# Rope attention in a six-layer decoder: another order of the work within a head's slot

## The chip, the cores and the metric

The kernel runs on one core of a Trainium2 chip, written by hand for its five engines: TensorE (PE in the profile), VectorE (DVE), ScalarE (ACT), GpSimd (POOL) and SyncE (SP, which issues DMAs). The metric is the device time of one execution in microseconds; lower is better.

## What is computed

Six sublayers run one after the other over 4 sequences of 512 tokens with 512 features, each followed by a residual addition and a layer norm: a causal attention, a cross attention, a quantised feed-forward block, the rope attention, a routed expert block and a 4-bit feed-forward block. The change lies in the fourth, the rope attention:

```
q, k, v = x Wq + bq, x Wk + bk, x Wv + bv        # 16 heads of 32 features
q, k = rope(q), rope(k)                          # x1 cos - x2 sin, x1 sin + x2 cos
scores = q k^T / sqrt(32), keys 52..383 masked   # 180 of 512 keys are kept
out = softmax(scores) v
x = layernorm(x + out Wo + bo)
```

## The kernel before

Each sublayer is a block in which every engine has its own program; they meet at semaphores. The function `attention` is shared by the three attention sublayers and takes a dictionary `prepare` with the work that makes a unit's queries and keys. A unit is half the heads (8) of one sequence, so the rope attention has 8 units. It is a pipeline over steps 0 to 9: in step s the engines prepare unit s (project, rotate, split, store to DRAM, reload stacked), take the row maxima of unit s - 1, and take the softmax and its product with v of unit s - 2. A step has 8 slots, one for each head of the units at work. All three run together in steps 2 to 7. Steps 8 and 9 have no preparation any more, and step 9 no maxima.

All numbers are held as two half-precision parts, so a product takes three matmuls for each of its terms. The exponential of a tile is computed twice by ACT from PSUM, into a full-precision tile `p_exp` and a half-precision tile `p_hi` (line 875); the low part `p_lo` is their difference, taken by POOL for the first key tile (line 1004) and by DVE for the second (line 914). The 180 kept keys are two key tiles of 90.

In what follows a half is four slots of a step, A, B, C and D, since two projected tiles are made in four slots: A projects a q tile (12 matmuls of 512 columns), C a k tile (12 of 180 columns), and B and D finish the tile of the slot before them. Heads 0 to 3 of a step are the first half, 4 to 7 the second.

In one slot each engine does, in this order:

- PE: scores of the softmax head's first key tile (line 774), the first two of four row-score blocks for the maxima (line 809; two blocks share a bank), in A and C the projection (line 1040, helper `product`), in some slots transposes of a finished output (line 1133) or half of an output projection's matmuls (line 1140), then scores of the second key tile (line 774), the other two row-score blocks (line 809), the second half of the output matmuls, and the product of the previous head's softmax with v (line 795).
- ACT: two exponentials of the first key tile, then `prepare["scalar"]`, then two exponentials of the second. `scalar` copies the projected tile with its bias to `flat` in A and C (line 1897, which waits for the projection), and casts the rotated tile to its high part in B and D (line 1903, which waits for DVE's addition in line 1914).
- DVE: normalises the head before the previous one (lines 922, 926), the first maximum (line 934), in B and D the addition `rotated` (line 1914), the second maximum, `p_lo` of the second key tile (line 914), in A and C the shuffle and the product with the sine (lines 1924, 1926), and work of the output projection and the layer norm in some slots.
- POOL: `p_lo` of the first key tile, then in A and C the product with the cosine (`by_cos`, line 1935, waits for `flat`), in B and D the low part of the rotated tile (line 1941, waits for the cast), and scatters of finished rows.
- SP, once a half: waits for the negated maxima, stores them as two extra rows of the q stack, then stores the prepared tile and reloads it stacked.

At the end of a half PE transposes the half's maxima (line 844) and DVE negates them (lines 968 and 971) before it frees the two row-score banks.

A head's two key tiles have a score bank each, the same two for every head. So PE's scores of a tile wait until ACT's second exponential of that tile is done for the head before. `p_exp`, `p_hi` and `p_lo` exist twice.

The order of the softmax head's two tiles within a slot comes from `tile_halves`, which for two tiles is (tile 0, tile 1); PE's `slot` and ACT's `slot` walk through it.

Of the kernel before, what the change touches and what calls it, by code (L numbers as in the profile page):

```python
# [24 lines left out]
def ds(start, size):  # L25
    return bass.ds(start, size)
# [642 lines left out]
def attention(core, cfg, q_stacks, k_stacks, v_hi, v_lo, v_at, prepare, finish, scratch, mask=None, mask_t=None,  # L669
# [13 lines left out]
    nc, HU, KT = core.nc, cfg.HU, cfg.n_kt  # L683
# [41 lines left out]
    preparing = lambda step: step < U and prepare["per_head"]  # L725
    halves = lambda n: (range(0, (n + 1) // 2), range((n + 1) // 2, n))
    tile_halves, group_halves = halves(KT), halves(NG)

    def exps_before(n, t):

        same = [k for k in range(KT) if k % n_s == t % n_s]
        earlier = [k for k in same if k < t]
        return (KT * n + earlier[-1] if earlier else KT * (n - 1) + same[-1]) + 1 + CREDIT_S

    def ring_use(u, h, half):


        return (HU * NG + 4) * u + h * NG + 2 * half

    def before(u, h, n=1):  # L740

        return (u - 1, h - n + HU) if isinstance(h, int) and h < n else (u, h - n)
# [4 lines left out]
    def half_of(i):  # L747
        return 0 if isinstance(i, int) and i < HALF // 2 else 1

    def pairs(engine, step, first, slot):  # L750

        if prepare["unrolled"]:
            for i in range(first, HU // 2):
                for j in range(2):
                    slot(step, i, j)
        else:
            with engine.Fori(first, HU // 2) as i:
                for j in range(2):
                    slot(step, i, j)

    with nc.Block() as block:
        @block.tensor
        def _(pe):
            def exp_scores(u, h, j, tiles):

                b = u % 2
                for t in tiles:
                    kn = cfg.key_tiles[t]
                    k0, q0 = sum(cfg.key_tiles[:t]), cfg.q_from[t]
                    bank = s_banks[t % n_s]  # L770
                    pe.wait_ge(exp_done, exps_before(HU * u + h, t))
                    for n, (qs, ks, rows) in enumerate(zip(q_stacks, k_stacks, cfg.rows)):
                        r = last_shift[1] if n == len(cfg.rows) - 1 else rows
                        last = nc.tensor.matmul(bank[0:kn, 0:BANK - q0], ks[b][0:r, ds(h * keys + k0, kn)],  # L774
                                                qs[b][0:r, ds(h * BANK + q0, BANK - q0)], start=(n == 0),
                                                stop=(n == len(cfg.rows) - 1 and not cfg.causal))
                    if cfg.causal:
                        last = nc.tensor.matmul(bank[0:kn, 0:P], core.ident16[:], mask_t[:], start=False, stop=True)
                    last.then_inc(scores_done, 1)
# [19 lines left out]
            def max_scores(u, h, n, groups):  # L799

                b = u % 2
                for g in groups:
                    qts = cfg.max_groups[g]
                    bank = ring[g % 2]
                    pe.wait_ge(ring_free, n + g + 1)
                    for i, qt in enumerate(qts):
                        w = extent(qt)
                        for m, (qs, ks, rows) in enumerate(zip(q_stacks, k_stacks, cfg.rows)):
                            last = nc.tensor.matmul(bank[:, i * keys:i * keys + w], qs[b][0:rows, ds(h * BANK + qt * P, P)],  # L809
                                                    ks[b][0:rows, ds(h * keys, w)], start=(m == 0),  # L810
                                                    stop=(m == len(cfg.rows) - 1 and not cfg.causal))
                        if cfg.causal:
                            last = nc.tensor.matmul(bank[:, w - P:w], core.ident16[:], mask[:], start=False, stop=True)
                    last.then_inc(ring_full, 1)

            def slot(step, i, j):

                h, half = 2 * i + j, half_of(i)
                m, c = step - 1, step - 2
                for part in range(2):  # L820
                    if on(c):
                        exp_scores(c, h, j, tile_halves[part])
                    if on(m):
                        max_scores(m, h, ring_use(m, h, half), group_halves[part])
                    if part == 0 and preparing(step):
                        prepare["tensor"](pe, step, i, j, HU * step + h, part_bank)
                    during("tensor_slot")(pe, step, h, part)
                if on(c) and not (c == 0 and isinstance(h, int) and h == 0):
                    values(*before(c, h), 1 - j)
# [33 lines left out]
        @block.scalar  # L863
        def _(act):
            act.sem_inc(exp_done, CREDIT_S)
            def exps(c, h, j, tiles):
                n = HU * c + h
                act.wait_ge(p_done, n + 1)
                act.wait_ge(first_done, n + 1)
                act.wait_ge(pv_done, n + 1)  # L870
                for t in tiles:
                    kn, w = cfg.key_tiles[t], BANK - cfg.q_from[t]
                    act.wait_ge(scores_done, KT * n + t + 1)
                    for dst, done in ((p_exp[j], full_done), (p_hi[j], exp_done)):
                        nc.scalar.activation(dst[0:kn, cfg.offset[t]:cfg.offset[t] + w], s_banks[t % n_s][0:kn, 0:w],  # L875
                                             ACT.Exp, scale=cfg.scale).then_inc(done, 1)

            def slot(step, i, j):
                h, half = 2 * i + j, half_of(i)
                if on(step - 2):  # L880
                    exps(step - 2, h, j, tile_halves[0])
                if preparing(step):
                    prepare["scalar"](act, step, i, j, HU * step + h, part_bank)
                if on(step - 2):
                    exps(step - 2, h, j, tile_halves[1])
                during("scalar_slot")(act, step, h)
                aside("scalar_slot")(act, step, i, j)

            for step in range(U + 2):
                aside("scalar")(act, step)  # L890
                for j in range(2):
                    slot(step, 0, j)
                if on(step - 3):
                    finish["scalar"](act, step - 3)
                aside("scalar_middle")(act, step)
                for j in range(2):
                    slot(step, 1, j)
                pairs(act, step, 2, slot)
            finish["scalar"](act, U - 1)
            aside("scalar_end")(act)  # L900
# [877 lines left out]
def rope_attention(core, a, scratch_hi, scratch_lo, sorted_x):  # L1778
# [11 lines left out]
    with ExitStack() as scope:  # L1790
# [68 lines left out]
        part = [sb("qk_part", 4 * S, F16) for _ in range(2)]  # L1859
# [30 lines left out]
        def scalar(act, u, i, order, n, bank):  # L1890
            tile, k = 4 * u + i, i % 2
            if order == 0:
                if tile >= 2:
                    act.wait_ge(swap_done, tile - 1)
                    act.wait_ge(cos_done, tile - 1)
                act.wait_ge(core.part_full, tile + 1)
                nc.scalar.activation(flat[k][:, 0:width(i)], bank[:, 0:width(i)], ACT.Identity,
                                     bias=bias_qk[:, u % 2 * 4 + i:u % 2 * 4 + i + 1]).then_inc(core.part_free, 1)
            else:
                if u >= 1:  # L1900
                    act.wait_ge(stored, 128 * (u - 1) + 64 * (i // 2 + 1))
                act.wait_ge(rotated_done, tile + 1)
                nc.scalar.copy(part[0][:, i * S:i * S + width(i)], rotated[k][:, 0:width(i)]).then_inc(hi_done, 1)
# [40 lines left out]
        def sync(sp, u, half):  # L1944
            sp.wait_ge(lo_done, 4 * u + 2 * (half + 1))
            parts_to_stacks(core, cfg, part, (scratch_hi, scratch_lo), stored, load, sp, u, half)

        attention(core, cfg, [q_stack], [k_stack], v_hi, v_lo,
                  lambda u, t, h: (u // 2 * 2 + t) * VT + (u % 2) * HU * (DH + 1) + h * (DH + 1),
                  dict(per_head=True, loads=6, parts=4, unrolled=True, tensor=tensor, scalar=scalar, vector=vector,  # L1950
                       vector_late=vector_late, gpsimd=gpsimd, sync=sync),
                  SpreadProjection(core, cfg, wo, ot, bias_o, core.psum[2]).parts(), scope, extra=SortRows(core, sorted_x, scope).hooks())


# [668 lines left out]
```

## Time and profile before

| | us |
|---|---|
| median of three runs | 2904.63 (2898.95 to 2910.19) |
| the profiled execution | 2899.34 |
| its span, first to last instruction | 2897.5 |
| PE busy in the span | 2260.1 (78%) |
| DVE busy | 1576.7 (54%) |
| ACT busy | 955.7 (33%) |
| POOL busy | 534.9 (18%) |

The shares are means over six sublayers with different limits. The rope attention's pipeline lies between about 1200 and 1590 us of the span. "Busy" is the time in which an engine executes; what lies between is waiting. A bracket at the end of a line of the timeline gives the idle time ahead of that instruction and the instruction of another engine that ended it. "DVEq", "PEq" and "SPq" are sequencers, "PEld" the load of weights on PE.

### The profile page before, as it was taken

The page shows a single profiled execution, that of the slowest core. Times are in us where ns is not written, and L with a number is a line of the kernel's source. Part 1 is how long each engine was busy: PE and PEld are TensorE (multiplying, and loading weights), DVE is VectorE, ACT ScalarE, POOL GpSimd, SP SyncE. Part 2 cuts the span into 40 slices and gives each one's busy share as a digit, 9 for nine tenths or more (in the row PEclk, how much of TensorE's full clock was granted, in tenths as well). Part 3 has the DMA queues.
Part 4 walks back from the last instruction along what each step waited for, and adds up shares of the span by engine and source line. Part 5 has one row for each costly group of instructions (what it writes and reads, how often), then busy time and mean ns, then how long its engine had stood idle before and what let it go on. Part 6 is the DMA issues. An engine that isn't in the chain of part 4 may idle for free. (4 is left out here: it accounts for less than half of the span.)

```text
span 2897.5 us, 44492 instructions
## 1 busy us (share of the span) xinstructions
PE 2260.1 (78%) x15813; PEld 1197.9 (41%) x15813; DVE 1576.7 (54%) x2873; ACT 955.7 (33%) x1810; POOL 534.9 (18%) x439
## 2 busy tenths in 40 slices
PE   4788887499508982667667596999999999999994
PEld 2455554055403442344444364444444444444441
DVE  4566665588657776466666264444444445444423
ACT  2356456166524552144445124111121111111110
POOL 2111342311103000133333131000010001100002
PEclk9799987599859995777777797999999999999997
DMA  4332340532043002011111401110101010100001
GB/s 105 107 99 71 92 132 31 138 67 45 1 174 116 0 0 70 31 50 38 53 46 36 175 2 37 51 44 0 43 0 43 0 43 0 43 0 0 0 0 58
DMA packets 113951, 147.97 MB, mean 51 GB/s; under 512 B 28176, under 2 KB 79504, under 8 KB 112272
## 3 DMA queue, kind: packets, MB, share of 16 engines
q1 hardware_dynamic: 101520, 125.08, 14.1%
q10 hardware_dynamic: 9216, 12.59, 1.5%
q0 software_dynamic: 3072, 8.41, 0.8%
q8 instruction: 88, 1.44, 0.2%
q14 instruction: 55, 0.45, 0.1%
HBM read 110.66 MB, written 35.05 MB: 50 GB/s over the span
## 5 line engine op out<-in xcount | busy, mean ns | idle before, releaser
L1040 PE MATMUL bank<-xt_hi,w 128*128 x2048 | 632.5, 386 | 43.2 <-POOL w L2513 38.2
L2439 DVE SCALAR_TENSOR_TENSOR inner<-bank,gelu 128x512 f32<-128x512 f32 x128 | 88.5, 691 | 595.3 <-PE bank L1040 595.3
L1040 PE MATMUL bank<-xt_lo,w 128*128 x1024 | 395.0, 386 | 0.0
L2376 PE MATMUL bank<-w,inner_part 128*128 128x512 f16 x1536 | 342.0, 379 | 0.0
L875 ACT ACTIVATE p_exp<-bank 128x512 f32<-128x512 f32 (+4 forms) x512 | 271.8, 531 | 193.3 <-PE bank L774 91.4
L1040 PEld LDWEIGHTS bank<-xt_hi,w 128*128 128x128 f16 x2048 | 203.3, 99 | 295.9 <-issue 62.2
L934 DVE TENSOR_REDUCE top<-bank 128x1 f32<-128x512 f32 (+5 forms) x512 | 263.3, 543 | 114.0 <-PE bank L809 107.0
L2406 ACT ACTIVATE gelu<-bank 128x512 f32<-128x512 f32 x128 | 76.4, 597 | 691.9 <-PE bank L1040 691.7
L1004 POOL TENSOR_TENSOR p_lo<-p_exp,p_hi 128x512 f16<-128x512 f32 (+1 forms) x160 | 189.8, 1186 | 560.4 <-ACT p_hi L875 491.8
L875 ACT ACTIVATE p_hi<-bank 128x512 f16<-128x512 f32 (+4 forms) x512 | 273.9, 536 | 0.0
L2513 POOL TENSOR_TENSOR w<-code,s_lo 128x768 f16 x56 | 100.3, 1813 | 844.9 <-DVE w L2483 844.9
L2376 PEld LDWEIGHTS bank<-w,inner_part 128*128 128x128 f16 x1536 | 150.1, 98 | 181.4
L914 DVE TENSOR_TENSOR p_lo<-p_exp,p_hi 128x768 f16<-128x768 f32 (+2 forms) x160 | 173.0, 1081 | 84.5 <-ACT p_hi L875 60.3
L809 PE MATMUL bank<-k_stack,q_stack 96*128 96x180 f16 (+4 forms) x512 | 122.2, 303 | 81.5 <-DVE top L934 41.8
L774 PE MATMUL bank<-q_stack,k_stack 98*90 98x512 f16 (+4 forms) x384 | 134.9, 383 | 44.3 <-ACT p_hi L875 39.5
L1040 PEld LDWEIGHTS bank<-xt_lo,w 128*128 128x128 f16 x1024 | 101.6, 99 | 124.1 <-issue 7.2
L795 PE MATMUL bank<-v_hi,p_hi 128*128 128x33 f16 (+1 forms) x1152 | 105.0, 182 | 11.2 <-DVE p_lo L914 10.6
L809 PEld LDWEIGHTS bank<-k_stack,q_stack 96*128 96x128 f16 x512 | 52.1, 109 | 136.3 <-DVE top L934 63.3
L795 PEld LDWEIGHTS bank<-v_hi,p_hi 128*128 128x128 f16 (+1 forms) x1152 | 96.0, 99 | 26.8 <-DVE p_lo L914 18.3
L795 PE MATMUL bank<-v_hi,p_lo 128*128 128x33 f16 (+1 forms) x1152 | 103.4, 181 | 0.0
L795 PE MATMUL bank<-v_lo,p_hi 128*128 128x33 f16 (+1 forms) x1152 | 103.4, 181 | 0.0
L2412 ACT CAST inner_part<-inner 128x512 f16<-128x512 f32 x128 | 78.4, 612 | 73.9 <-DVE inner L2439 73.9
(245 smaller groups left out, 4060.8 us busy)
## 6 DMA issues: line engine op xcount, KB each, us to landing
q_stack<-qk_parts_hi SPq DMA_DIRECT2D x64, 128.0 KB, 2.3
qk_parts_hi<-qk_part SPq DMA_DIRECT2D x48, 128.0 KB, 1.9
qk_parts_lo<-qk_part SPq DMA_DIRECT2D x48, 128.0 KB, 1.8
raw<-in_x_t SPq DMA_DIRECT2D x16, 256.0 KB, 4.6
k_stack<-qk_parts_hi SPq DMA_DIRECT2D x32, 128.0 KB, 3.0
q_stack<-qk_parts_lo SPq DMA_DIRECT2D x32, 128.0 KB, 2.6
x<-in_x SPq DMA_DIRECT2D x4, 1024.0 KB, 7.4
raw<-in_ctx ACTq DMA_DIRECT2D x16, 256.0 KB, 2.9
```

The lines of the kernel that those rows point to most:

```text
L774: last = nc.tensor.matmul(bank[0:kn, 0:BANK - q0], ks[b][0:r, ds(h * keys + k0, kn)], qs[b][0:r, ds(h * BANK + q0, BANK - q0)], start=(n = ...
L795: last = nc.tensor.matmul(out, pp[j][0:kn, at:at + P], vv[0:kn, ds(col, dv1)], start=(t == tiles[0] and m == 0), stop=(t == tiles[-1] and ...
L809: last = nc.tensor.matmul(bank[:, i * keys:i * keys + w], qs[b][0:rows, ds(h * BANK + qt * P, P)], ks[b][0:rows, ds(h * keys, w)], start=( ...
L875: nc.scalar.activation(dst[0:kn, cfg.offset[t]:cfg.offset[t] + w], s_banks[t % n_s][0:kn, 0:w], ACT.Exp, scale=cfg.scale).then_inc(done, 1)
L914: nc.vector.tensor_tensor(p_lo[j][0:kmax, BANK:], p_exp[j][0:kmax, BANK:], p_hi[j][0:kmax, BANK:], ALU.subtract).then_inc(p_done, 1)
L934: nc.vector.tensor_reduce(top[u % 2][:, ds(h * TB + qts[0], k)], ring[g % 2][:, 0:k * w].rearrange("p (q k) -> p q k", q=k), AX.X, ALU.max ...
L1004: nc.gpsimd.tensor_tensor(p_lo[j][0:kmax, 0:BANK], p_exp[j][0:kmax, 0:BANK], p_hi[j][0:kmax, 0:BANK], ALU.subtract).then_inc(first_done, 1)
L1040: last = nc.tensor.matmul(out, lhs(a, c), rhs(b, c), start=(c == 0 and n == 0), stop=(c == chunks - 1 and n == 2 and not more))
L2376: last = nc.tensor.matmul(core.psum[4 + t][:], part[p][n][:, t * P:(t + 1) * P], w[j][n % 2][q][:, (4 + n // 2) * GROUP:(5 + n // 2) * GROUP],
L2412: nc.scalar.copy(part[0][n][:], inner[n % 2][:]).then_inc(hi_done, 1)
L2439: nc.vector.scalar_tensor_tensor(inner[n % 2][:], core.psum[2 * (n % 2) + 1][:], H_SCALE / W_SCALE, gelu[n % 2][:], ALU.mult, ALU.mult).th ...
L2513: nc.gpsimd.tensor_tensor(w[j][e][1][:, at], values(e), s_lo[:], ALU.mult).then_inc(w_lo_done, 1)
```

## The change

With a new switch `scores_first`, which only the rope attention sets, both key tiles belong to the first part of a slot and none to the second. On PE a slot then begins with the scores of both key tiles, and row scores, projection and the rest follow. On ACT it begins with all four exponentials. ACT's part of the preparation is cut in two: the copy to `flat` stays in `scalar`, after the exponentials, and the cast moves to `scalar_late`, which comes behind it. The instructions and their waits are the same.

```
+    score_halves = (range(KT), ()) if prepare.get("scores_first") else tile_halves
...
                     if on(c):
-                        exp_scores(c, h, j, tile_halves[part])
+                        exp_scores(c, h, j, score_halves[part])
...
                 if on(step - 2):
-                    exps(step - 2, h, j, tile_halves[0])
+                    exps(step - 2, h, j, score_halves[0])
                 if preparing(step):
                     prepare["scalar"](act, step, i, j, HU * step + h, part_bank)
                 if on(step - 2):
-                    exps(step - 2, h, j, tile_halves[1])
+                    exps(step - 2, h, j, score_halves[1])
+                if preparing(step) and "scalar_late" in prepare:
+                    prepare["scalar_late"](act, step, i, j)
...
-            else:
+
+        def scalar_late(act, u, i, order):
+            tile, k = 4 * u + i, i % 2
+            if order == 1:
                 if u >= 1:
                     act.wait_ge(stored, 128 * (u - 1) + 64 * (i // 2 + 1))
                 act.wait_ge(rotated_done, tile + 1)
...
-                       vector_late=vector_late, gpsimd=gpsimd, sync=sync),
+                       scores_first=True, scalar_late=scalar_late, vector_late=vector_late, gpsimd=gpsimd, sync=sync),
```

## Rows read from the trace of the kernel before

**Rows 1.** stretches: length, busy of PE, PEld, DVE, ACT, POOL, clock, DMA share, GB/s

```profile
1305.80:1327.50 21.70, 15.85 (x149) 9.78 (x149) 12.65 (x32) 10.40 (x23) 8.07 (x8) 0.66 0.15 43
...
1555.00:1582.00 27.00, 17.95 (x238) 11.30 (x237) 17.93 (x45) 20.61 (x38) 13.01 (x11) 0.50 0.06 21
```

**Rows 2.** groups of instructions on DVE, 1242.8 to 1522.5: busy, mean, idle before, releasers

```profile
L934 DVE TENSOR_REDUCE top<-bank 128x2 f32<-128x360 f32 x96 | 49.6, 525 | 59.4 <-PE bank L809 59.3
L914 DVE TENSOR_TENSOR p_lo<-p_exp,p_hi 90x512 f16<-90x512 f32 x48 | 37.5, 781 | 38.2 <-ACT p_exp L875 20.7 <-ACT p_hi L875 16.5 <-issue 1.1
```

**Rows 3.** timeline of DVE, one half: start, duration, instruction, idle before it

```profile
1312.51 0.53 DVE L934 TENSOR_REDUCE top<-bank 128x2 f32<-128x360 f32 x1 [4.97 <-PE bank L809]
1313.95 0.90 DVE L914 TENSOR_TENSOR p_lo<-p_exp,p_hi 90x512 f16<-90x512 f32 x1 [0.90 <-ACT p_hi L875]
...
1317.38 0.68 DVE L1914 TENSOR_TENSOR rotated<-by_cos,by_sin 128x512 f32<-128x512 f32 x1
...
1319.84 0.78 DVE L914 TENSOR_TENSOR p_lo<-p_exp,p_hi 90x512 f16<-90x512 f32 x1 [1.33 <-ACT p_exp L875]
...
1320.95 1.00 DVE L934 TENSOR_REDUCE top<-bank 128x2 f32<-128x360 f32 x2
1322.37 0.69 DVE L914 TENSOR_TENSOR p_lo<-p_exp,p_hi 90x512 f16<-90x512 f32 x1 [0.41 <-ACT p_hi L875]
...
1326.92 0.69 DVE L914 TENSOR_TENSOR p_lo<-p_exp,p_hi 90x512 f16<-90x512 f32 x1 [1.05 <-ACT p_exp L875]
```

**Rows 4.** timeline of ACT in the same half

```profile
1312.21 0.69 ACT L1897 ACTIVATE flat<-bank,bias_qk 128x512 f32<-128x512 f32 x1 [5.90 <-PE bank L1040]
1312.80 0.58 ACT L875 ACTIVATE p_exp<-bank 90x512 f32<-90x512 f32 x1
1313.27 0.59 ACT L875 ACTIVATE p_hi<-bank 90x512 f16<-90x512 f32 x1
...
1318.15 0.62 ACT L1903 CAST qk_part<-rotated 128x512 f16<-128x512 f32 x1 [3.33 <-DVE rotated L1914]
1318.68 0.58 ACT L875 ACTIVATE p_exp<-bank 90x512 f32<-90x512 f32 x1
...
1321.20 0.59 ACT L875 ACTIVATE p_exp<-bank 90x512 f32<-90x512 f32 x1 [0.19 <-PE bank L774]
...
1325.52 0.34 ACT L1903 CAST qk_part<-rotated 128x180 f16<-128x180 f32 x1 [1.78 <-DVE rotated L1914]
```

**Rows 5.** timeline of PE in the same half

```profile
1311.88 0.44 PE L774 MATMUL bank<-q_stack,k_stack 98*90 98x512 f16 x1
1312.16 0.32 PE L809 MATMUL bank<-k_stack,q_stack 96*128 96x180 f16 x2
...
1317.52 0.48 PE L809 MATMUL bank<-k_stack,q_stack 96*128 96x180 f16 x2 [1.34 <-DVE top L934]
...
1320.45 0.64 PE L774 MATMUL bank<-q_stack,k_stack 98*90 98x512 f16 x1
1320.88 0.51 PE L809 MATMUL bank<-k_stack,q_stack 96*128 96x180 f16 x2
```

**Rows 6.** waits: p_lo in step 8, then in steps 8 and 9 together

```profile
DVE p_lo L914 <- ACT p_hi L875: 3.3, 6, 0.8
...
DVE p_lo L914 <- ACT p_hi L875: 11.3, 11, 3.4
```

**Rows 7.** waits of SP's queue, 1220 to 1600: total, times, longest

```profile
SPq L1026 <- DVE neg_lo L971: 229.1, 16, 18.2
```

**Rows 8.** line 1040 by halves: length, busy of PE, PEld, clock, DMA; and the sum

```profile
1305.80:1327.50 21.70, 7.34 (x24) 3.60 (x24) 0.66 0.15 43
...
1351.00:1375.10 24.10, 3.85 (x24) 2.10 (x24) 0.97 0.13 38
...
sum 279.70, PE 73.40 PEld 37.95; mean PE 6.12 PEld 3.16
```

**Rows 9.** timeline of POOL in the same half

```profile
1313.04 1.26 POOL L1935 TENSOR_TENSOR by_cos<-flat,cos 128x512 f32<-128x512 f32 x1 [5.50 <-ACT flat L1897]
```

## The prediction, made before the change was run

> **What bounds the kernel now.** The change touches the rope attention alone, so I read its stretch, and by halves of a step (four slots A, B, C, D; the names are those of the section on the kernel). The table by stretches comes first [rows 1]: in the half from 1305.8 to 1327.5 no engine is full. PE is busy for 15.85 us of 21.7, DVE for 12.65, ACT for 10.40, POOL for 8.07. So a chain of waits sets the pace, and the next view is who waits for whom. On DVE, over the twelve halves in which projection, row scores and exponentials all run (steps 2 to 7, 1242.8 to 1522.5, 279.7 us), there are only two large waits [rows 2]: the maxima wait 59.4 us for the row scores of PE, and the 48 subtractions p_lo wait 38.2 us for ACT. With few idle spells beside these, DVE's own order is nearly the clock of the stretch: what ends a wait on DVE shortens it, unless the next wait grows.
>
> The third view is DVE's own order in that half [rows 3], with ACT [rows 4] and PE [rows 5] laid beside it. In slot A the second maximum waits 4.97 us for the 12 q matmuls; then p_lo waits another 0.90. ACT shows why: it stands at the bias copy (flat) until 1312.21, since that waits for the projection, and only then come the exponentials of A's second key tile, though their scores need nothing of the projection. In slot B p_lo waits 1.33 us, because ACT stands at the cast of the rotated tile until 1318.15 (it waits for DVE's own addition at 1317.38) and runs B's second pair behind it. In slot C it waits 0.41: PE puts the second scores behind projection and transposes, at 1320.45, and ACT starts on them at 1321.20. In slot D it waits 1.05, behind the cast again. So ACT is not too slow, it is in the wrong place four times in a half: 3.69 us in this one, 38.2 in twelve.
>
> **The change part by part.** No instruction is added or removed; everything below is order, for the 64 slots in which exponentials run.
>
> First part, the wait of p_lo. Both pairs of exponentials now stand ahead of flat and cast. A: both pairs are done before ACT goes to wait for the projection, so the 0.90 goes. B: flat ends at about 1312.9 as before; four exponentials at 0.48 each (1312.80 to 1313.27 [rows 4]) end at about 1314.9, while p_lo would be reached at about 1317.1: the 1.33 goes. C: addition and cast of B come some 1.2 us earlier (A's gain), the cast ends at 1317.4, four exponentials end at 1319.2, p_lo comes up at 1320.1: the 0.41 goes. D: behind flat of C there is time again: the 1.05 goes. Gain 38.2 us if nothing grows in its place [rows 2].
>
> Second part, the second scores on PE. In A they stand between the last q matmul and the row scores for which DVE waits: 1311.88 to 1312.16, 0.28 us [rows 5], and 0.43 for the same step in slot C (1320.45 to 1320.88), which is the low one of the clock's two levels (1.2 and 2.4 GHz); at the high one it is half, 0.22. They move ahead, under DVE's end of the half. I take 0.25 x 12 = 3.0 us, bounds 2.6 to 5.2.
>
> Third part, what is late next. Slot C: before, the two maxima ran back to back from 1320.95, and the row scores came at 1320.88, so PE and DVE were level. DVE now comes 0.28 + 0.90 + 1.33 = 2.5 us earlier; PE's first row scores of C (1317.52, waiting for DVE's maximum) only by the 1.2 of slot A, and the second by 0.43 more, since the second scores leave the way. So 2.5 - 1.6 = 0.9 us comes back as a wait for PE. That holds where transposes stand in slot C and DVE has no layer norm work: four halves of twelve (both of step 3, the first of steps 4 and 6), 3.6 us; with about 0.3 in three slots D that have transposes or output projection ahead of the second row scores I take 4.6. Bounds: nothing, or 0.9 in all twelve, 10.8.
>
> Fourth part, steps 8 and 9, which have no projection. Step 8: p_lo waits 3.3 us for ACT [rows 6], of which I take all, and 0.5 for second scores that no longer stand behind output matmuls: 3.8. Step 9: 11.3 - 3.3 = 8.0 us of waits [rows 6], but there ACT is busy for 20.61 of 27.0 us [rows 1] and must work through its exponentials in any order; I take 1, bounds 0 and 8.
>
> What is moved and costs nothing: the cast and POOL's subtraction behind it (lo of the projected tile) feed the stores on SP. SP is not waiting for them: it stands at the negated maxima for 229.1 us, 16 times [rows 7], and has the stores behind that, so its cover is the wait for neg_lo. In slot D the cast started at 1325.52, as soon as DVE's addition was done, and will again. If the cover were gone, stores would be later by under 1 us, and their data are read a step later (279.7 / 6 = 47 us). The same order on POOL (p_lo of the first tile, then by_cos or lo) stays; its p_lo now waits for exponentials that come earlier. The Sqrt with its table loads stays at a slot's end, behind all four exponentials, as before. The second call for no tiles issues only waits, which ACT had before too. The two other attention stages don't set the switch and keep their order.
>
> An operation whose price may change: p_lo on DVE takes 0.90 us beside POOL's by_cos (1313.04 for 1.26) and 0.69 in slot D with POOL idle [rows 3, 9]; the mean of 48 is 0.781 [rows 2]. The new order shifts what runs beside what. All at 0.69 would be 4.4 us less, all at 0.90 5.7 us more; I take no change, nearest to the mean, and keep both ends.
> The Trainium skill (GPSIMD Engine Reference, Key points) says that GpSimd shares its SBUF interfaces with VectorE and contends with VectorE instructions that read two SBUF inputs, as p_lo does. These rows agree with it. It speaks against a change that moves VectorE's work into POOL's busy time, and by it the sum would move inside those same two ends.
>
> The sum: 38.2 + 3.0 - 4.6 + 3.8 + 1.0 = 41.4 us. The profiled execution took 2899.34 us (span 2897.5 and 1.84 around it), so 2857.9 in its terms. It lay 5.3 us under the median of the three runs, 2904.63, and for that median I forecast 2863. With all bounds on one side it would be 2863 - 4.6 - 4.4 - 2.2 - 7 = 2845 (no wait comes back, p_lo at 0.69, 5.2 for the second part, all of step 9); on the other 2863 + 6.2 + 5.7 + 0.4 + 1 = 2876.
>
> **The rivals.** (1) The waits stay in part: they turn into waits for PE's row scores in B and C of every half. For: four slots C were level already [rows 3, 5]. Against: most of DVE's wait for PE lies in A, behind the q matmuls. Of 41.4 us B's and C's share in twelve halves goes, 12 x 1.6 = 19, less the 4.6 already taken: gain 27, time 2878.
>
> (2) PE's clock rises. The 24 projection matmuls of a half are busy 7.34 us at a granted clock of 0.66 and 3.85 at 0.97 [rows 8]. The new order leaves PE less idle time ahead of the q matmuls and fills it with scores. All twelve halves take 73.40, so the ten others 6.57 in the mean. If these came to 3.85 too, and all of it lay on the path, each would shrink by 2.7 us: 27 more, time 2836. Against: the idle spell while PE waits for the last maximum of a half stays.
> The Trainium skill (TensorE: Matmul & The Clock Gate, What's actually happening) says that the throttled state is the default and activity releases it. The half at 0.97 has output matmuls in addition, which agrees; by that rule a denser stretch is this rival, not the sum.
>
> (3) The clock falls: the scores are bunched, and PE then waits longer in one piece. If all halves took 7.34 us: 12 x 7.34 - 73.4 = 15 us back, time 2878.
>
> (4) Slower: TensorE comes to wait for the exponentials. Both scores of a head now stand ahead of row scores and projection, and both wait until the previous head's exponentials have freed their banks. If ACT, held up at a cast, is late, everything behind on PE is late by up to four exponentials, 1.92 us a slot. In three slots of every half, 36 slots, that is 69 us: 2863 + 69 = 2932. It eats the gain from 41.4 / 1.92 = 22 slots on. Against: by the times worked out above B's exponentials end at 1314.9 and PE needs its banks for C at about 1315, ahead of row scores that wait until 1316.1 for DVE; C's end at 1319.2, and PE needs them at 1320.1. The slack is about 1 us, so it can't be ruled out.
>
> **How the numbers follow.** Forecast 0.57, rival 1 0.13, rival 2 0.18, rival 3 0.07, rival 4 0.05. The bounds give 2845 to 2876, rivals 2 and 3 stretch it to 2836 and 2878, and a bound beside them a little further; I give 2835 to 2886, which leaves out rival 4 and the far ends of 1 and 2. About 0.5% (14.5 us) can be told from no change: faster by more holds for the forecast, rivals 2 and 3 and most of 1, 0.88; within it, what is left of 1 and the mild form of 4, 0.07; slower 0.05.
>
> **What would show it.** p_lo's waits for ACT in steps 2 to 7 fall from 38.2 us to under 5; if not, the first part is wrong. The maxima's wait for PE stays within 55 to 65 us; well above, rival 1 or 3, well below, rival 2, to be told by the granted clock by halves and the time of the 24 matmuls. A wait of the scores for p_hi on PE that is larger than now is rival 4. SP's stores must still follow the negated maxima at once. The half worked through should shrink from 21.7 to about 18.6 us (0.28 + 3.69 - 0.9 less). The prediction is wrong above all if PE, not DVE, sets the pace once p_lo waits no more.

## The result and the profile after

The changed kernel takes 2860.58 us (median of four runs, 2858.3 to 2863.03) against 2907.41 for the kernel before (four runs, 2898.95 to 2914.62). The ratio is 0.9826, with a 95% interval of 0.9806 to 0.9847: 46.8 us less, where 41.4 were forecast. The time itself, forecast as 2863, is 2.4 us off; that it lies nearer than the gain is luck, since the kernel before took 2.8 us more here than the 2904.63 on which the forecast was set.

The profiled execution took 2860.7 us (span 2858.9). That is 38.6 us less span than before, but the sublayers ahead of the rope attention were 15.8 us slower in this profile: its projection began at 1210.0 us, at 1194.1 before, and in the ten profiles of this study it began anywhere from 1194.1 to 1213.2 though nothing ahead of it differs. From there to the first transposes of the next sublayer the time fell from 427.0 to 376.4 us. Of these 50.6 us, 42.0 lie in the twelve halves (279.8 to 237.7 from one negated maximum to the next), 3.2 in step 8 (32.5 to 29.3), 2.1 in step 9, and 3.3 in steps 0 and 1, where no exponentials run yet and the order is as it was (48.6 to 45.3; 48.9 in one of the later profiles, so this is not the change's).

The groups of DVE's instructions in the twelve halves answer to [rows 2]: busy time, mean in ns, idle time ahead and what ended it.

```profile
L937 DVE TENSOR_REDUCE top<-bank 128x2 f32<-128x360 f32 x96 | 49.6, 525 | 51.2 <-PE bank L810 51.2
L917 DVE TENSOR_TENSOR p_lo<-p_exp,p_hi 90x512 f16<-90x512 f32 x48 | 36.8, 767 | 2.6 <-issue 2.6
L1920 DVE TENSOR_TENSOR rotated<-by_cos,by_sin 128x512 f32<-128x512 f32 (+1 forms) x24 | 15.5, 647 | 0.0
...
L227 DVE TENSOR_SCALAR x<-x,norm_mean_var,norm_rstd 128x512 f32<-128x512 f32 x8 | 10.4, 1298 | 0.1
```

The wait of `p_lo` fell from 38.2 us to 2.6. The profile puts those 2.6 down to "issue", time in which the engine waited for nothing that the profile shows. They are six waits of 0.43 us, all in slot C, and by their times they are still for ACT, as shown below. The maxima's wait for PE did not take its place, it fell too, from 59.4 to 51.2.

The timeline of DVE in the half that the prediction worked through (1307.6 to 1324.3 now) answers to [rows 3]; ACT's, below it, to [rows 4]; PE's to [rows 5].

```profile
1312.83 0.53 DVE L937 TENSOR_REDUCE top<-bank 128x2 f32<-128x360 f32 x1 [3.52 <-PE bank L810]
1313.28 0.68 DVE L917 TENSOR_TENSOR p_lo<-p_exp,p_hi 90x512 f16<-90x512 f32 x1
...
1316.42 0.79 DVE L1920 TENSOR_TENSOR rotated<-by_cos,by_sin 128x512 f32<-128x512 f32 x1
...
1317.57 0.67 DVE L917 TENSOR_TENSOR p_lo<-p_exp,p_hi 90x512 f16<-90x512 f32 x1
...
1318.58 0.96 DVE L937 TENSOR_REDUCE top<-bank 128x2 f32<-128x360 f32 x2
1319.97 0.95 DVE L917 TENSOR_TENSOR p_lo<-p_exp,p_hi 90x512 f16<-90x512 f32 x1 [0.43 <-issue]
...
1323.65 0.68 DVE L917 TENSOR_TENSOR p_lo<-p_exp,p_hi 90x512 f16<-90x512 f32 x1
```

```profile
1308.40 0.59 ACT L876 ACTIVATE p_exp<-bank 90x512 f32<-90x512 f32 x1
1308.88 0.60 ACT L876 ACTIVATE p_hi<-bank 90x512 f16<-90x512 f32 x1
1312.76 0.69 ACT L1900 ACTIVATE flat<-bank,bias_qk 128x512 f32<-128x512 f32 x1 [3.27 <-PE bank L1043]
...
1315.20 0.60 ACT L876 ACTIVATE p_hi<-bank 90x512 f16<-90x512 f32 x1
1317.32 0.62 ACT L1909 CAST qk_part<-rotated 128x512 f16<-128x512 f32 x1 [1.51 <-DVE rotated L1920]
...
1319.29 0.59 ACT L876 ACTIVATE p_hi<-bank 90x512 f16<-90x512 f32 x1
```

```profile
1310.24 0.63 PE L1043 MATMUL bank<-xt_lo,wqk 128*128 128x512 f16 x1
...
1311.39 0.38 PE L1043 MATMUL bank<-xt_lo,wqk 128*128 128x512 f16 x1
...
1312.47 0.32 PE L810 MATMUL bank<-k_stack,q_stack 96*128 96x180 f16 x2
...
1315.86 0.41 PE L775 MATMUL bank<-q_stack,k_stack 98*90 98x512 f16 x1 [0.56 <-ACT p_hi L876]
...
1316.72 1.09 PE L1043 MATMUL bank<-x_kept,wqk 128*128 128x180 f16 x12
1317.65 0.60 PE L1136 MATMUL bank<-ident,o 128*128 128x128 f32 x4
1318.09 0.32 PE L810 MATMUL bank<-k_stack,q_stack 96*128 96x180 f16 x2
```

Read the four `p_lo` first: in A, B and D none waits any more. ACT has the second pair of slot A behind it at 1309.48, before it goes to wait 3.27 us for the projection, and the second pair of slot B at 1315.80, before it waits for `rotated`. The `p_lo` of slot C still waits 0.43 us. It starts at 1319.97, 0.09 us after ACT's last exponential of that slot ends (1319.29 and 0.59), just as in the kernel before a `p_lo` that waited for ACT started 0.09 us after the exponential ([rows 3, 4]: 1313.95 behind 1313.86); all six waits of this kind end so. ACT is late here because it has the cast of slot B first, at 1317.32, which waits for DVE's addition. Then look at PE in slot C. The forecast had it late there. The two maxima still run back to back at 1318.58, and PE's row scores came at 1318.09, half a microsecond ahead. PE was quicker than before: the 12 k matmuls took 1.09 us and the 4 transposes 0.60, where the same instructions took 2.01 and 1.06 in the kernel before. The clock rose within the q matmuls of slot A: the earlier ones take 0.63 us each (the low level, 1.2 GHz), the later ones 0.38 (2.4 GHz).

The windows of this half and the sum of the twelve, first for all engines (columns as in [rows 1]), then for the projection's line alone (as in [rows 8]):

```profile
1307.60:1324.30 16.70, 12.25 (x149) 7.83 (x149) 12.37 (x33) 10.25 (x21) 9.06 (x8) 0.81 0.19 55
...
1307.60:1324.30 16.70, 5.20 (x24) 2.56 (x24) 0.81 0.19 55
...
sum 237.70, PE 65.56 PEld 32.39; mean PE 5.46 PEld 2.70
```

The half shrank from 21.7 to 16.7 us, where about 18.6 were forecast; its granted clock went from 0.66 to 0.81 and its projection from 7.34 to 5.20 us. Over the twelve halves the projection fell from 73.40 to 65.56 us and the mean clock rose from 0.75 to 0.82. SP still stands at the negated maxima (the waits of its queue: total, times, longest; [rows 7]), and from the first of them on it never waits for POOL's low part. Its one wait of 3.0 us for POOL lies in step 0, ahead of all maxima; the kernel before has the same one, 4.1 us, just ahead of the window of [rows 7].

```profile
SPq L1029 <- DVE neg_lo L974: 175.8, 16, 15.4
```

### The profile page after: what moved, and what is told of

Its sections match the earlier page's. It is cut to its first block and busy times, and to the rows that moved or that the text cites. A ratio compares the mean times of both kernels' runs of the same rounds, so it can differ in the third digit from the quotient of the medians.

```text
span 2858.9 us, 44438 instructions
## 1 busy us (share of the span) xinstructions
PE 2242.9 (78%) x15813; PEld 1184.6 (41%) x15813; DVE 1581.5 (55%) x2873; ACT 955.1 (33%) x1810; POOL 544.0 (19%) x439
## 3 DMA queue, kind: packets, MB, share of 16 engines
q1 hardware_dynamic: 101520, 125.08, 14.3%
## 5 line engine op out<-in xcount | busy, mean ns | idle before, releaser
L775 PE MATMUL bank<-q_stack,k_stack 98*90 98x512 f16 (+4 forms) x384 | 125.8, 379 | 51.3 <-ACT p_hi L876 46.0
L810 PE MATMUL bank<-k_stack,q_stack 96*128 96x180 f16 (+4 forms) x512 | 115.9, 295 | 56.7 <-DVE top L937 31.0
L1941 POOL TENSOR_TENSOR by_cos<-flat,cos 128x512 f32<-128x512 f32 (+1 forms) x32 | 36.2, 1132 | 354.6 <-ACT flat L1900 354.6
```

## The experiments

The theory: the gain is the end of `p_lo`'s wait, since DVE's own order is the clock of these halves. Against it stood that PE's earlier scores do the work, that TensorE's clock does, or that one of the two parts alone loses. DVE's account of the twelve halves, from the same views of each kernel, decides between them. Each length is DVE's busy time, the two waits, the wait of the negation where there is one, and 4 to 6 us of small gaps.

| kernel | time, us | twelve halves | maxima wait for PE | p_lo waits | DVE busy | clock |
|---|---|---|---|---|---|---|
| before | 2907.41 | 279.8 | 59.4 | 38.2 | 176.1 | 0.75 |
| after | 2860.58 | 237.7 | 51.2 | 2.6 | 178.0 | 0.82 |
| ACT's part alone | 2878.83 | 254.6 | 57.5 | 13.4 | 177.8 | 0.81 |
| PE's part alone | 2907.36 | 289.2 | 71.4 | 39.8 | 172.6 | 0.72 |
| after, casts between the pairs | 2896.33 | 272.4 | 68.2 | 26.4 | 172.4 | 0.77 |
| before + 4 unused matmuls | 2901.17 | 273.9 | 51.5 | 37.9 | 176.8 | 0.79 |
| after + 4 unused matmuls | 2851.23 | 229.8 | 38.7 | 2.6 | 178.8 | 0.87 |
| after, 4 q matmuls early | 2842.88 | 215.1 | 24.8 | 3.5 | 177.5 | 0.87 |
| after, 6 q matmuls early | 2833.34 | 214.1 | 21.7 | 4.2 | 176.6 | 0.85 |
| after, 12 q matmuls early | 2832.96 | 216.9 | 11.9 | 8.3 | 177.7 | 0.84 |

**ACT's part alone.** PE keeps its old order; against the changed kernel:

```
-                        exp_scores(c, h, j, score_halves[part])
+                        exp_scores(c, h, j, tile_halves[part])
```

> ScalarE takes the new order (both pairs of exponentials, then the bias copy, the cast last), TensorE keeps the old one (second scores behind row scores and projection). If the gain of 47 us (2907 to 2861) comes from ScalarE standing in the wrong place, the waits of p_lo in slots B and D (1.33 and 1.05 us) go, those in A and C stay in good part, since the second scores still come behind the projection, and in A the bias copy is about 1.4 us later: 12 x 2.4 = 29 us less something, time 2876 to 2885. If it comes from TensorE's order and its clock, the time stays above 2895.

Measured: 2878.83 us, ratio 0.9904 (0.9874 to 0.9934), inside the expected 2876 to 2885. The groups on DVE:

```profile
L937 DVE TENSOR_REDUCE top<-bank 128x2 f32<-128x360 f32 x96 | 49.9, 525 | 57.5 <-PE bank L810 57.5
L917 DVE TENSOR_TENSOR p_lo<-p_exp,p_hi 90x512 f16<-90x512 f32 x48 | 34.3, 715 | 13.4 <-ACT p_hi L876 11.2 <-issue 2.2
```

Two thirds of `p_lo`'s wait go, and 11.2 us stay: ACT now runs the second pair next, but its scores stand on PE behind projection and transposes.

**PE's part alone.** Here ACT keeps its old order, so the kernel before gets only the switch and the first two of the diff's hunks:

```
+    score_halves = (range(KT), ()) if prepare.get("scores_first") else tile_halves
...
-                        exp_scores(c, h, j, tile_halves[part])
+                        exp_scores(c, h, j, score_halves[part])
```

> TensorE takes the new order (scores of both key tiles first), ScalarE keeps the old one (cast and bias copy between the pairs). By my theory this brings rival 4 about: the second scores of C wait for B's second exponentials, which stand behind the cast until about 2.1 us after the row scores of C could have started (1319.7 against 1317.5 in the half worked through), and row scores and k projection wait behind them: 12 x 2.2 = 26 us more, less 3 for the second scores of A, and the waits of p_lo stay: 2920 to 2940, slower than before. If TensorE's order is what brings the gain, the time is under 2885.

Measured: 2907.36 us, ratio 1.0010 (0.9984 to 1.0036). The expected 2920 to 2940 was missed. PE's timeline of the same half, then DVE's, then the largest waits of the scores in the twelve halves:

```profile
1325.45 0.66 PE L775 MATMUL bank<-q_stack,k_stack 98*90 98x512 f16 x1 [3.89 <-ACT p_hi L876]
1325.90 0.51 PE L810 MATMUL bank<-k_stack,q_stack 96*128 96x180 f16 x2
1326.20 2.01 PE L1041 MATMUL bank<-x_kept,wqk 128*128 128x180 f16 x12
1328.00 1.06 PE L1134 MATMUL bank<-ident,o 128*128 128x128 f32 x4
```

```profile
1325.49 0.77 DVE L915 TENSOR_TENSOR p_lo<-p_exp,p_hi 90x512 f16<-90x512 f32 x1 [1.33 <-ACT p_exp L876]
...
1329.40 0.53 DVE L935 TENSOR_REDUCE top<-bank 128x2 f32<-128x360 f32 x1 [2.28 <-PE bank L810]
```

```profile
PE bank L775 <- ACT p_hi L876: 50.6, 22, 4.8
```

The mechanism is rival 4 as the prediction told it: ACT is at the cast, so C's second scores wait 3.89 us for a bank, and row scores, k projection and transposes queue behind them. Of the 50.6 us that PE waits, though, the halves lengthen by only 9.4. Much of it falls in time that PE would have spent waiting for DVE anyway: ahead of the row scores it waited 37.0 us for DVE in the kernel before and 11.3 here. Of the 3.89 us only 2.28 reach a maximum. In all the maxima wait 12.0 us more, and DVE is busy 3.5 less. Step 8 and step 9, without a cast to wait for, give back 3.4 and 2.8 us, and steps 0 and 1 lay 2.3 lower, so in the profiles the whole comes out even.

**Casts between the pairs.** The changed kernel, with the cast of slots B and D where it stood before:

```
-                    exps(step - 2, h, j, score_halves[0])
+                    exps(step - 2, h, j, score_halves[0] if j == 0 or not prepare.get("scores_first") else tile_halves[0])
+                if preparing(step) and "scalar_late" in prepare:
+                    prepare["scalar_late"](act, step, i, j)
...
-                    exps(step - 2, h, j, score_halves[1])
-                if preparing(step) and "scalar_late" in prepare:
-                    prepare["scalar_late"](act, step, i, j)
+                    exps(step - 2, h, j, score_halves[1] if j == 0 or not prepare.get("scores_first") else tile_halves[1])
```

> The changed kernel with one part undone: in slots B and D the cast stands between the two pairs of exponentials again, while A and C keep all exponentials ahead of the bias copy, and TensorE keeps the new order. If each wait stands for itself, p_lo's waits in B and D come back, 12 x 2.4 = 29 us, and TensorE waits for the exponentials behind the cast as in pe_only, where about 2.3 us of it reached the maxima in slot C: 12 x 2.3 = 27 us at most, less what the first wait hides. Time 2890 to 2915. If the casts' place is of little worth, under 2880.

Measured: 2896.33 us, ratio 0.9950 (0.9917 to 0.9982), so 35.8 of the 46.8 us are lost; 2890 to 2915 were expected. Waits in the twelve halves, with those lines left out that don't bear on it:

```profile
DVE top L937 <- PE bank L810: 68.2, 30, 4.8
...
PE bank L775 <- ACT p_hi L876: 42.5, 13, 4.8
```

With PE's new order the place of the cast, which waits for DVE's addition, matters most. With it in the way ACT is late with the second pair, DVE waits for `p_lo`, and PE's early scores wait for a bank as in the run before.

**What the clock is worth.** Before PE transposes a half's maxima it stands idle. Four matmuls of 512 columns whose product nobody reads fill that spell; they write the projection's bank, which the projection then starts afresh. The same lines went into both kernels:

```
+                if "early" in prepare:
+                    prepare["early"](pe, step, half, part_bank)
                 if on(m):
                     pe.wait_ge(ring_free, ring_use(m, HALF * (half + 1), half) + 2)
...
+        def early(pe, step, half, bank):
+            u, i = step + half, 2 - 2 * half
+            if u >= cfg.units:
+                return
+            pe.wait_ge(core.part_free, 4 * u + i + 1)
+            for c in range(4):
+                nc.tensor.matmul(bank[:], w[0][:, c % DC * NQK:c % DC * NQK + P], core.xt_hi[:, c % DC * TOK:c % DC * TOK + S],
+                                 start=True, stop=True)
```

> The changed kernel with 4 further matmuls of 512 columns at the end of each half, ahead of the transposes of the maxima, where TensorE idles for 2.1 us; they write the projection's bank, which the next projection starts afresh, and no result uses them. If the rest of the gain beyond the removed waits came from TensorE's clock (24 projection matmuls of a half 6.1 us before, 5.5 after, 3.85 in the fast halves), a filled idle spell raises the clock further and these matmuls come near 3.85: up to 12 x 1.6 = 19 us, time 2841 to 2855. If the clock doesn't follow, the time is 2858 to 2868 (the transposes come up to 0.5 us later in twelve halves).

> The kernel before with the same 4 unused matmuls at the end of each half as in dummy4. It asks how much of the change's 47 us is TensorE's clock. If the order is the cause and the clock an extra, p_lo still waits about 38 us, the 24 projection matmuls get faster as they did in dummy4 (by about 13 us in twelve halves) and the time falls by 6 to 14 us, to 2893 to 2902. If the change's gain was the clock's in the main, the time falls by 25 us or more.

Measured: 2851.23 us on the changed kernel, ratio 0.9786 (0.9734 to 0.9838), and 2901.17 us on the kernel before, ratio 0.9973 (0.9950 to 0.9995). On the changed kernel, the windows of the projection's line for one half and the sum, then the maxima's group:

```profile
1302.50:1318.40 15.90, 4.41 (x24) 2.33 (x24) 0.93 0.20 58
...
sum 229.80, PE 52.19 PEld 27.97; mean PE 4.35 PEld 2.33
```

```profile
L939 DVE TENSOR_REDUCE top<-bank 128x2 f32<-128x360 f32 x96 | 49.6, 524 | 38.7 <-PE bank L810 38.7
```

The projection takes 52.19 us instead of 65.56 at a mean clock of 0.87, and the maxima wait 12.5 us less; the halves are 7.9 us shorter. The time falls by 9.4 us, inside the expected 2841 to 2855, but its interval overlaps that of the changed kernel (0.9806 to 0.9847), so the times alone don't settle it. On the kernel before, the same lines took the clock from 0.75 to 0.79, the projection from 73.40 to 65.41 us (8.0 less, where 13 were expected) and the maxima's wait from 59.4 to 51.5. These are just the projection and the wait that the changed kernel has (65.56 and 51.2), but `p_lo` still waits:

```profile
L936 DVE TENSOR_REDUCE top<-bank 128x2 f32<-128x360 f32 x96 | 49.6, 525 | 51.5 <-PE bank L809 51.4
L916 DVE TENSOR_TENSOR p_lo<-p_exp,p_hi 90x512 f16<-90x512 f32 x48 | 37.9, 790 | 37.9 <-ACT p_exp L877 20.7 <-ACT p_hi L877 16.2 <-issue 1.0
```

A clock rise that gives the projection this much is so worth 8.7 us of the time (2909.87, the kernel before on that chip, less 2901.17; by the interval 1.5 to 14.5) and 5.9 us of the twelve halves (there the negation also came to wait 1.8 us more, as the transposes stand behind the unused matmuls). The change gave 46.8 and 42.1; most of that is not the clock's.

**Real work in the idle spell.** Instead of unused matmuls, the first 6 of the next q tile's 12 stand there, and the projection continues with the others. Two more kernels move 4 and all 12 (`EARLY = 4`, `EARLY = 12`). The core of the edit, against the changed kernel:

```
+            if i % 2 == 0:
+                project_q(u, i, bank, range(EARLY if 4 * u + i else 0, 3 * DC)).then_inc(core.part_full, 1)
+                return
...
+        EARLY = 6
...
+        def early(pe, step, half, bank):
...
+            project_q(u, i, bank, range(EARLY))
```

> The changed kernel with the first 6 of the 12 q matmuls of the next slot A issued ahead of the transposes of the maxima, into the idle spell of 2.1 us. If the chain of a half is the one I described (q matmuls, second maximum, DVE's work to D, transposes, negation, row scores, q matmuls), 6 x 0.43 = 2.6 us leave it and up to 0.5 us come back as later transposes: 12 x 2 = 24 us, time 2830 to 2842. If TensorE's idle spell is off the path, the time is 2858 to 2868.

> As early6, but 4 of the 12 q matmuls ahead of the transposes: 4 x 0.43 = 1.7 us fit into the idle spell of 2.1 us. By the chain the gain is 12 x 1.7 = 20 us on the changed kernel's 2861, time 2836 to 2846, a little over early6's 2833.

> As early6, but all 12 q matmuls ahead of the transposes of the maxima. If the idle spell of 2.1 us is what there is to gain, the rest of the projection delays the transposes by 3 us and the negation with them: no more gain than early6, time 2826 to 2842, with the wait moved from the second maximum to the negation. If the projection's place is free, the wait of the maxima disappears without a new one, under 2815.

Measured: 2833.34 us with 6, ratio 0.9741 (0.9701 to 0.9782); 2842.88 with 4, 0.9762 (0.9725 to 0.9799); 2832.96 with 12, 0.9746 (0.9708 to 0.9783). With 6, two lines of DVE's timeline in the corresponding half, and the waits of the twelve halves:

```profile
1297.97 0.28 DVE L973 TENSOR_SCALAR neg_hi<-bank 16x128 f16<-16x128 f32 x1 [1.64 <-PE bank L847]
...
1300.50 0.53 DVE L939 TENSOR_REDUCE top<-bank 128x2 f32<-128x360 f32 x1 [0.84 <-PE bank L810]
```

```profile
DVE top L939 <- PE bank L810: 21.5, 21, 2.3
...
DVE neg_hi L973 <- PE bank L847: 7.2, 4, 2.9
```

and with 12:

```profile
DVE neg_hi L973 <- PE bank L847: 14.9, 11, 3.4
DVE top L939 <- PE bank L810: 11.8, 12, 1.8
```

The second maximum of slot A, which waited 4.97 us at first and 3.52 in the changed kernel, waits 0.84. In return the negation comes to wait, because the transposes now stand behind matmuls. From 6 to 12 matmuls 9.8 us of the one wait turn into 7.7 of the other and 4.1 for `p_lo`, and the time stays. All three beat both kernels. Their intervals overlap, so these runs don't tell which of them is best; 6 is enough. The clock alone doesn't explain the gain: with the spell filled by unused matmuls it was no lower (0.87 against 0.85), and the halves took 229.8 us where they take 214.1 with 6.

## Why the prediction was right, and where it was wrong

**The first part, p_lo's wait, holds in slots A, B and D, and misses in C.** 38.2 us were to go and 35.6 went. The other 2.6 are waits in slot C of six halves, which had 1.5 us there before. Counted from the start of the half worked through, the step had ACT's exponentials of slot C done at 13.4 us and DVE there at 14.3; ACT was done at 12.3 and DVE there at 11.9. That ACT stood in the wrong place, and was not too slow, is shown by ACT's part alone (24.8 us of the wait go with the same instructions) and by the run with the casts moved back. That both engines' orders are needed is shown by the two halves of the change: −29.0 us for ACT's (2907.8 to 2878.83), nothing for PE's, −46.8 together. The last 17 us of the twelve halves (254.6 to 237.7) come only when PE delivers the second scores early and ACT takes them early.

**The third part, "what is late next", is the term that was mis-sized.** 4.6 us (the terms named there add up to 4.5) were to come back as waits for PE in slots C and D, and 3.0 to go in slot A. By DVE's timelines the twelve waits in slot A sum to 49.0 us before and 44.0 after, and the other slots' to 10.3 and 7.2. So 3.1 us went where 4.6 were to come. In none of the four halves that the step names does a maximum of slot C wait; what is late there is ACT, by 0.43 us. The step took PE's pace in slot C from the kernel before, at the clock's low level; there k projection and transposes were 2.01 − 1.09 + 1.06 − 0.60 = 1.38 us shorter in the changed kernel, more than the 0.9 us by which PE was to be late. The wait of the maxima, stated as 55 to 65, came out at 51.2, with the clock 0.07 higher: that is rival 2, in part. It was put at 27 us; the 7.8 us that the projection lost and the 8.7 us of the unused matmuls in the kernel before are its measure here. Rivals 1 and 3 did not come: the maxima's wait fell and the clock rose. The second part, 3.0 us for the scores moved out of slot A, is not shown: slot A's waits fell by 5.0, but in the kernel before with the unused matmuls, at the same projection time and in the old order, they fell by 7.1, from 49.0 to 41.9.

**The sum of the twelve halves**, by DVE's account: 35.6 from `p_lo`, 8.2 from the maxima, 0.2 from small gaps, less 1.9 of busy time, is 42.1; forecast were 36.6. The half worked through was to shrink by 3.1 us and shrank by 5.0: slot A's wait gave 1.45 (0.28 forecast), `p_lo` 3.26 (3.69), busy time 0.28, and the 0.9 in slot C did not come.

**Step 8** was forecast at 3.8 us and gave 3.2, but not as told. Most of it was laid to ACT's order; but ACT's part alone left step 8 at 33.3 us, and PE's alone brought it to 29.1. `p_lo` waited 3.1 us there with the one and 1.1 with the other: the second scores had stood behind output matmuls, and ACT was late because they were. Step 9 gave 2.1 where 1 was taken, inside its bounds of 0 and 8.

**The price of p_lo** was held at its mean of 0.781 us, and it came out at 0.767. But DVE's busy time rose by 1.9 us all the same, in work that the prediction had not looked at: `rotated` from a mean of 507 to 647 ns, the layer norm's scaling from 879 to 1298, against `by_sin`, which became cheaper (18.5 to 15.3 us in all). The last section shows such a case beside POOL.

**Rival 4** was judged rightly as to its mechanism and its guard: PE does wait for the exponentials (50.6 us) when ACT is held at a cast, and little when the casts come last. By the prediction's own sign rival 4 is there in small all the same: the scores wait 9.0 us for `p_hi` in the changed kernel, 0.6 at the longest, against 5.8 before, and the maxima behind them wait less than before. Its price was far too high. 1.92 us in each of 36 slots were 69 us; with the mechanism fully at work the halves lost 9.4. The wait on PE was counted as if all of it were on the path. The expectation for PE's part alone repeated that error.

**What SP waits for** stayed the negated maxima, as stated.

## What to carry to other kernels

On an engine that works in order, work whose inputs are there belongs ahead of an instruction that waits for another engine, and the producer's order has to follow the consumer's: either alone gave 29 us or nothing, both gave 47. Keep the account on the engine whose order paces the stretch (busy time, each wait by what ends it), and price a wait elsewhere only by what of it reaches that engine. Hold a wait that the profile puts down to "issue" against the times of the other engines: here it was ACT's. When one wait is gone, look for the idle spell that feeds the next: real matmuls in the spell ahead of the transposes took another 27 us.

## What the runs showed of the hardware

Unused matmuls raised the clock of the matmuls behind them. At the end of the half worked through PE idles 2.11 us ahead of the transposes (the row below), and after it the scores and the first q matmuls run at the low level. With the spell filled, the granted clock of the twelve halves rose from 0.82 to 0.87 and the same projection took 52.19 us instead of 65.56.

```profile
1323.88 0.37 PE L845 MATMUL bank<-ident,top 128*16 128x128 f32 x1 [2.11 <-DVE top L937]
```

The Trainium skill (TensorE: Matmul & The Clock Gate, What's actually happening) says that the throttled state is the default and that activity releases it; these runs agree, 0.82 against 0.87.

DVE and POOL can hold each other up for most of an instruction. Two lines of DVE's timeline and one of POOL's, of the changed kernel:

```profile
1355.76 0.68 DVE L917 TENSOR_TENSOR p_lo<-p_exp,p_hi 90x512 f16<-90x512 f32 x1
1356.36 1.66 DVE L1171 TENSOR_TENSOR x<-x,bias_o 128x512 f32<-128x512 f32 x1
```

```profile
1355.91 1.56 POOL L1947 TENSOR_TENSOR qk_part<-rotated,qk_part 128x512 f16<-128x512 f32 x1 [2.04 <-ACT qk_part L1909]
```

The bias addition takes 0.68 us with POOL idle (at 1504.82). Here it takes 1.66: POOL's subtraction ends at 1357.47, and the addition 0.55 later, at 1358.02. POOL's own 1.56 us (1.19 for the same subtraction at 1318.08) began under DVE's `p_lo`. By these times each stood while the other worked. The Trainium skill (SBUF — State Buffer, SBUF: two separate sides) describes the port pair that both share as an exclusive lock and not as a split of bandwidth; these three rows agree. Read so, a changed order moves the cost about, since it changes which two instructions meet; no run here varied that alone.

POOL paid most. Its three groups in the twelve halves, whose means were 1166, 951 and 827 ns before, have become dearer by 3.7, 5.7 and 3.9 us in all:

```profile
L1007 POOL TENSOR_TENSOR p_lo<-p_exp,p_hi 90x512 f16<-90x512 f32 x48 | 59.7, 1244 | 44.3 <-ACT p_hi L876 44.1
L1941 POOL TENSOR_TENSOR by_cos<-flat,cos 128x512 f32<-128x512 f32 (+1 forms) x24 | 28.5, 1187 | 37.9 <-ACT flat L1900 37.9
L1947 POOL TENSOR_TENSOR qk_part<-rotated,qk_part 128x180 f16<-128x180 f32 (+1 forms) x25 | 24.6, 983 | 37.7 <-ACT qk_part L1909 37.7
```

DVE's groups show no wait for POOL, so I find no cost of these 13.3 us beyond the 1.9 us of DVE's own.
